# Keys split beside the state space, first attention strips loaded in its tail, two output banks, and a short ending for the last attention tile

## The chip, the cores and the metric

The kernel runs on one core of one Trainium2 chip. The metric is the device time of one execution in microseconds (us). The program is one decoder layer with four phases that run one after the other; between two phases all engines meet at a barrier.

## What is computed

The layer takes x, eight sequences of 256 tokens with 512 features (2048 tokens), and a context of the same shape. The reference, cut to what matters:

```python
x = x + mamba2(layernorm(x))            # in_proj, conv of 4 taps, silu, chunked state space,
                                        # gate, group norm, out_proj: 32 heads of 128
def xattn(q, k, v):                     # q = layernorm(x), k = v = context
    qh = q.reshape(b * 8, 32, 512)      # a "head" is 32 tokens; the 512 features attend
    kh = k.reshape(b * 8, 32, 512)
    vh = v.reshape(b * 8, 32, 512)
    qk = einsum('bdm,bdn->bmn', qh, kh) / sqrt(32)
    return einsum('bmn,bcn->bcm', softmax(qk), vh)
x = x + xattn(layernorm(x), ctx, ctx)
x = x + moe_ffn(layernorm(x))           # 4 experts, token i goes to expert i % 4
```

All is float32. The kernel gets near that accuracy by splitting an operand into a high part, rounded to the matmul format fp32r, and a low part, what is left. Each product then takes three matmuls (high·high, high·low, low·high).

## The kernel before

**Phases.** `state_inputs` (to about 330 us), `state_space` (to about 1663 us), `cross_attention` (to about 1998 us), `experts`. Semaphores order the engines within a phase; each engine's instructions stand in the order of the code, and the DMAs of one queue are issued in order by the engine SP (SyncE). A wait that SP has to make holds all that SP issues after it.

**State space.** There are 128 steps, in 16 rounds `g` of 8 steps `s`, and a tail of 6 steps. A step takes one head of one chunk of 512 tokens: TensorE projects it into bank `b_hs`, ScalarE and VectorE make the convolution and the activation (`xs`), TensorE turns it (`b_turn`), projects the gate (`b_gate`) and multiplies the decays (`b_y`), VectorE makes `hf`, ScalarE and GpSimd split it in `h_hi` and `h_lo`, GpSimd sums squares in `sqsum`. Of every four heads a chunk is projected out: `project` makes one 128-token tile `i` of it in one step, 12 matmuls into the single bank `b_out`, and VectorE adds it to `acc` (`add`, L1102). The plan `EARLY`/`TILES` puts two such tiles in step 0, none in step 6 and one in each other step. In steps 2 and 6 `statistics` sums `sqsum` over the channels with tiny matmuls (L877) into a few columns of `b_hs[1]`; VectorE reads these (`vare`, L1144). The next projection into `b_hs` waits for that read (`vare_ok`), and `project` waits for the add of the tile before (`acc_ok`).

**Weights.** They are loaded to `raw` (four slots) by SP and split by ScalarE and GpSimd in steps 0, 1, 5, 6 and 7. Steps 2, 3 and 4 have no splits. SP's step begins with `load_decay`, which waits until ScalarE has used up an older row (`fall_ok`), then come the weights.

**Tail of the state space.** It also prepares tiles 0 and 1 of the attention: SP loads two query tiles (L859) and two key tiles (L862); ScalarE and GpSimd split the keys (L1035, L1083), VectorE does the statistics of the query rows in tail step 2 (L1170 to L1175) and normalises them in tail step 3 (L1179), ScalarE and GpSimd split them (L1038, L1089), and SP stores the parts to DRAM (L867). The last projections go to `b_out`, `b_gate`, `b_turn` and `b_out`.

**Attention.** There are 16 tiles of 128 tokens, four to a round. The parts in DRAM come back as *strips*: three DMAs for the keys and three for the queries of a tile (`strips`, L1309), each 32 partitions by 4 by 512, which stack high, high and low parts in `stack[w]`. A tile k goes through: 16 score matmuls with a maximum each (L1453 on TensorE, L1622 on VectorE, two banks `b_s`), the transposed scores (L1466), the exponentials (L1557 on ScalarE), values and sums (L1479, L1490). In step k the queries and keys of tile k + 2 are normalised and split (`high`, `low`) and stored. The sums are inverted by way of DRAM: store the few sums (L1335), load them spread over 128 partitions (L1340), reciprocal (L1613), store (L1346), load each inverse to 32 partitions (L1353); then GpSimd multiplies and adds the residual (`scale`, L1421 and L1426) and SP stores the tile (L1386).

## Time and profile before

| | us |
|---|---|
| median of 3 runs | 2174.16 (2173.77 to 2178.09) |
| the profiled execution's own time | 2172.05 |
| its span, first to last instruction | 2170.3 |
| TensorE busy | 2029.4 (94% of the span) |
| VectorE, ScalarE, GpSimd busy | 1465.9, 1258.8, 886.8 |
| mean granted TensorE clock | 0.971 of full |

The profile is of one execution. A row of the timeline has the start, the length, the engine, the line, the operation and its tiles; in brackets stands how long the engine had been idle before and what released it. "PE" is TensorE's matmul, "PEld" its weight load, "SPq" and "ACTq" the issue of a DMA by SyncE or ScalarE, "DVE" VectorE, "POOL" GpSimd. Matmuls are pipelined and their ends are modelled.

### The profile page before, as it was taken

The numbers are of one execution on the slowest core, as the hardware profiler recorded it, in microseconds if no ns is written. First come the engines' busy times: TensorE is split into PE (matmuls) and PEld (weight loads), VectorE is DVE, ScalarE is ACT, GpSimd is POOL, SyncE is SP. The second block draws the span as 40 slices with busy tenths as digits, with TensorE's granted clock in tenths as the row PEclk, the third lists the DMA queues.
The fourth block names the chain that finished last, engine by engine and source line by source line (L and its number), as shares of the span: only waits on it lengthen the run. The fifth ranks groups of instructions, "written<-read, shape, count | busy, mean of one in ns | idle before, by whom it ended". The sixth has DMA issues, their size and how long they took to land. (4 is left out here: it accounts for less than half of the span.)

```text
span 2170.3 us, 28737 instructions
## 1 busy us (share of the span) xinstructions
PE 2029.4 (94%) x9864; PEld 1545.8 (71%) x9864; DVE 1465.9 (68%) x2205; ACT 1258.8 (58%) x2499; POOL 886.8 (41%) x691
## 2 busy tenths in 40 slices
PE   5898978999999999999999999999996899995898
PEld 4676867888888888888888888888884333331677
DVE  5787866777766776777776776777674777761653
ACT  3455547566666665665665765765661577774432
POOL 1233333453553543543553543644543123321542
PEclk9999999999999999999999999999998799998899
DMA  4142224131232221235421223221214768853433
GB/s 159 51 151 76 85 96 150 54 83 55 58 101 88 60 77 56 63 127 160 122 73 44 74 81 91 81 66 46 84 44 119 207 188 226 221 158 93 147 94 101
DMA packets 197839, 222.97 MB, mean 103 GB/s; under 512 B 17984, under 2 KB 124608, under 8 KB 197440
## 3 DMA queue, kind: packets, MB, share of 16 engines
q1 hardware_dynamic: 197264, 220.36, 34.5%
q8 instruction: 80, 1.31, 0.3%
q10 hardware_dynamic: 432, 0.79, 0.2%
q14 instruction: 63, 0.52, 0.1%
HBM read 176.53 MB, written 44.56 MB: 102 GB/s over the span
## 5 line engine op out<-in xcount | busy, mean ns | idle before, releaser
L1114 DVE SCALAR_TENSOR_TENSOR s_cb<-b_hs,convp,s_cb 128x510 f32<-128x510 f32 (+2 forms) x384 | 286.8, 747 | 328.0 <-ACT s_cb L995 317.8
L1064 POOL TENSOR_TENSOR s_h_lo<-s_hf,s_h_hi 128x512 fp32r<-128x512 f32 x128 | 170.1, 1329 | 399.0 <-ACT s_h_hi L1004 398.8
L995 ACT ACTIVATE s_cb<-b_hs,convp 128x512 f32<-128x512 f32 x128 | 99.3, 776 | 327.0 <-PE b_hs L173 319.3
L1622 DVE TENSOR_REDUCE x_mx<-x_b_s 128x1 f32<-128x512 f32 x256 | 168.3, 685 | 86.6 <-PE x_b_s L1453 86.2
L983 ACT ACTIVATE s_lm<-s_csl,cs 128x128 f32<-128x128 f32 x512 | 199.8, 390 | 0.0
L1557 ACT ACTIVATE x_pt<-x_b_t 128x512 f32<-128x512 f32 x256 | 148.6, 597 | 75.4 <-PE x_b_t L1466 71.7
L1049 POOL TENSOR_TENSOR s_w_lo<-s_raw,s_w_hi 128x512 fp32r<-128x512 f32 x64 | 98.9, 1565 | 144.5 <-ACT s_w_hi L964 144.5
L897 PE MATMUL s_b_out<-s_o_hi,s_h_hi 128*128 128x512 f32 x504 | 149.5, 419 | 6.8 <-DVE acc L1102 6.8
L940 PE MATMUL s_b_y<-s_lm,s_xt 128*128 128x256 f32 x512 | 152.3, 379 | 0.0
L1453 PEld LDWEIGHTS x_b_s<-x_stack_k,x_stack_q 96*128 96x128 f32 x256 | 51.3, 201 | 136.2 <-DVE x_mx L1622 103.8
L1453 PE MATMUL x_b_s<-x_stack_k,x_stack_q 96*128 96x512 f32 x256 | 123.6, 491 | 24.8 <-DMA x_stack_k<-key_hi 13.8
L1049 POOL TENSOR_TENSOR s_o_lo<-s_raw,s_o_hi 128x512 fp32r<-128x512 f32 x64 | 85.2, 1345 | 132.7 <-ACT s_o_hi L973 132.7
L1164 DVE TENSOR_TENSOR s_lm<-s_lm,s_cbt 128x768 f32<-128x768 f32 x128 | 138.1, 1079 | 0.9 <-ACT s_lm L1027 0.9
L897 PE MATMUL s_b_out<-s_o_lo,s_h_hi 128*128 128x512 f32 x504 | 136.4, 392 | 0.0
L897 PE MATMUL s_b_out<-s_o_hi,s_h_lo 128*128 128x512 f32 x504 | 135.7, 391 | 0.0
L1018 ACT ACTIVATE s_xs<-s_cb 128x512 f32<-128x512 f32 x128 | 80.7, 631 | 82.9 <-DVE s_cb L1114 82.9
L1078 POOL TENSOR_TENSOR s_sqsum<-s_sqsum,s_sq 128x512 f32<-128x512 f32 x96 | 123.5, 1286 | 0.0
L897 PEld LDWEIGHTS s_b_out<-s_o_lo,s_h_hi 128*128 128x128 f32 x504 | 95.1, 189 | 22.1
L1027 ACT ACTIVATE s_lm<-s_lm 128x768 f32<-128x768 f32 x128 | 108.4, 847 | 4.1
L897 PEld LDWEIGHTS s_b_out<-s_o_hi,s_h_lo 128*128 128x128 f32 x504 | 94.6, 188 | 21.8
L1102 DVE SCALAR_TENSOR_TENSOR acc<-s_b_out,s_rstd,acc 128x512 f32<-128x512 f32 x126 | 94.3, 748 | 22.5 <-PE s_b_out L897 22.5
L1137 DVE SCALAR_TENSOR_TENSOR s_sg<-s_sg,s_b_gate 128x512 f32<-128x512 f32 x128 | 87.2, 681 | 32.2 <-ACT s_sg L1023 32.2
(250 smaller groups left out, 5085.1 us busy)
## 6 DMA issues: line engine op xcount, KB each, us to landing
s_csl<-decay_rows SPq DMA_DIRECT2D x128, 256.0 KB, 3.7
s_raw<-in_winT SPq DMA_DIRECT2D x124, 256.0 KB, 4.2
s_raw<-in_woutT SPq DMA_DIRECT2D x64, 256.0 KB, 4.2
cbt_rows<-b_cbt SPq DMA_DIRECT2D x16, 768.0 KB, 4.1
s_cbt<-cbt_rows SPq DMA_DIRECT2D x32, 384.0 KB, 5.1
b_raw<-in_winT SPq DMA_DIRECT2D x36, 256.0 KB, 4.9
x_stack_q<-query_hi SPq DMA_DIRECT2D x32, 256.0 KB, 5.9
m_raw<-in_gu SPq DMA_DIRECT2D x32, 256.0 KB, 3.1
```

The source lines that it names most:

```text
L897: mm = pe.matmul(out_bank(s, tail)[:, :], a[:, q, j, t], b[:, j, :], start=(m == 0 and j == 0), stop=(m == 2 and j == HPG - 1))
L940: pe.matmul(b_y[:, t:t + S], xt[:, s2 % 2, 2 * b, :], lm[:, s2 % 2, b, 0:S], start=(b == 0), stop=False, skip_group_check=True)
L983: act.activation(lm[:, s1 % 2, b, c * P:(c + 1) * P], csl[:, s1 % 4, at:at + P], ACT.Relu, bias=col, scale=-1.0).then_inc(fall_ok, 1)
L1027: act.activation(m, m, ACT.Exp, scale=-1.0).then_inc(exp_ok, 1)
L1049: pool.tensor_tensor(w, src, hi.bitcast(F32), ALU.subtract).then_inc(lo_ok, 1)
L1064: pool.tensor_tensor(h_lo[:, s2 // HPG, s2 % HPG, :], hf[:, s2 % 2, :], h_hi[:, s2 // HPG, s2 % HPG, :].bitcast(F32), ALU.subtract).then_i ...
L1078: pool.tensor_tensor(sqsum[:, :], sqsum[:, :], sq[:, :], ALU.add).then_inc(sum_ok, 1)
L1114: dve.scalar_tensor_tensor(out=o, in0=two(b_hs[s % 2][:, :])[:, :, 0:S - d], scalar=sh.convp[:, bass.ds(j, 1), CTAPS - 1 - d], in1=o, op0= ...
L1164: dve.tensor_tensor(m, m, cbt[:, s1, :], ALU.mult).then_inc(m_ok, 1)
L1453: pe.matmul(b_s[m % 2][:, :], stack[0][0:PK, s, i, j * P:(j + 1) * P], stack[1][0:PK, s, i, :], start=True, stop=True).then_inc(s_ok, 1)
L1557: act.activation(pt[:, i, h, :], bank(m)[:, :], ACT.Exp, scale=SCALE).then_inc(exp_ok, 1)
L1622: dve.tensor_reduce(mx[:, j, i:i + 1], b_s[m % 2][:, :], AX_X, ALU.max).then_inc(max_ok, 1)
```

## The change

1. **Two shared regions.** `sh.first` and `sh.second` are kept from `state_inputs` to the end of the attention. The first holds `x_hi`, `x_lo` and later the stack of keys. The second holds the second half's parts in `state_inputs`, then `w_hi` and `cbt` of the state space, and later the stack of queries.
2. **Banks.** The state space has two banks `b_out[i % 2]` and a bank of its own for `b_var`. `project` now waits for the add of the tile before the previous one. `in_proj` no longer waits for `vare_ok`; `statistics` waits for it instead of for the convolution. The ring of `xs` goes from 4 to 3.
3. **Keys.** In steps 2 and 4 of each of the 16 rounds half a key tile (128x256) is split: SP loads it in steps 0 and 3, ScalarE copies it at the end of the step, GpSimd subtracts at the end of its step, SP stores both parts in steps 3 and 5. The key splits leave the attention and the tail.
4. **Tail.** The query statistics move from tail step 2 to tail step 0, normalising from 3 to 1. After the last gate projection SP issues the 12 strips of key tiles 0 to 3; after the query parts are stored, the 6 strips of query tiles 0 and 1. SP ends the phase when all 18 have landed.
5. **Last attention tile.** VectorE inverts `ssum` itself, in two halves of 256 columns; GpSimd multiplies and adds by halves, and SP stores by halves.

```diff
+LOW = (2, 1)
+READY = (2, 4)
+def strip(eng, sh, w, t, c):
+    of = (sh.d_q, sh.d_k)[w][int(c == LOW[w])][t * P:(t + 1) * P, :].rearrange("(h p) e -> p h e", p=XD)
+    return eng.dma_start(sh.stack[w][XD * c:XD * (c + 1), t % 4, :, :].bitcast(F32), of)
 # state_space
+    KEYS = (2, 4)
+        kpart = sb("kpart", [P, 2, E // 2], F32)
-        b_gate, b_turn, b_y, b_out = ps("b_gate"), ps("b_turn"), ps("b_y"), ps("b_out")
+        b_gate, b_turn, b_y, b_out = ps("b_gate"), ps("b_turn"), ps("b_y"), [ps("b_out0"), ps("b_out1")]
-        b_var = b_hs[1][:, 0:NT]
+        b_var = ps("b_var")[:, 0:NT]
 # SP, in a step
+                    if s - 1 in KEYS:
+                        u, at = key_part(g, s - 1)
+                        sp.wait_ge(klo_ok, u + 1)
+                        for part in range(2):
+                            sp.dma_start(sh.d_k[part][at], kpart[:, 1 - part, :]).then_inc(k_st, 16)
+                    if s in (0, 3):
+                        u, at = key_part(g, KEYS[s // 3])
+                        after(sp, k_st, 32 * u)
+                        sp.dma_start(kpart[:, 0, :], sh.d_ctx[at]).then_inc(k_ld, 16)
 # SP, behind the last step
-                sp.wait_ge(fall_ok, NFALL * NS * R)
+                sp.wait_ge(gate_ok, NS * R)
+                sp.wait_ge(k_st, 32 * 2 * R)
+                for t in range(READY[1]):
+                    for c in range(PARTS):
+                        strip(sp, sh, 1, t, c).then_inc(strip_ld, 16)
...
+                sp.wait_ge(m_ok, NS * R)
+                sp.wait_ge(part_st, 32 * nx)
+                for t in range(READY[0]):
+                    for c in range(PARTS):
+                        strip(sp, sh, 0, t, c).then_inc(strip_ld, 16)
+                sp.wait_ge(strip_ld, 16 * PARTS * sum(READY))
 # TensorE
-                    pe.wait_ge(conv_ok, 3 * k)
+                    after(pe, vare_ok, u)
-                        if stats(g, s - 1, first) is not None:
-                            pe.wait_ge(vare_ok, stats(g, s - 1, first) + 1)
-                    after(pe, acc_ok, NT * u + i - (min(s - 2, 2) if tail and s > 2 else 0))
+                        after(pe, acc_ok, NT * u + i - 1)
 # ScalarE and GpSimd, in a step
+                        if s in KEYS:
+                            act.wait_ge(k_ld, 16 * (u + 1))
+                            act.activation(kpart[:, 1, :].bitcast(F32R), kpart[:, 0, :], ACT.Copy).then_inc(khi_ok, 1)
+                    if not tail and s in KEYS:
+                        pool.wait_ge(khi_ok, u + 1)
+                        pool.tensor_tensor(a.bitcast(F32R), a, kpart[:, 1, :], ALU.subtract).then_inc(klo_ok, 1)
 # VectorE
-                    if tail and nx and s == 2:
+                    if tail and nx and s == 0:
 # cross_attention: VectorE, then GpSimd, behind the last step
+                for i in range(2):
+                    c = slice(i * E // 2, (i + 1) * E // 2)
+                    dve.reciprocal(rsum[:, p, c], ssum[:, p, c]).then_inc(recip_ok, 1)
+                for i in range(2):
+                    pool.wait_ge(recip_ok, LAST + i + 1)
+                    pool.tensor_tensor(o[:, p, c], pv[:, p, c], rsum[:, p, c], ALU.mult).then_inc(scaled_ok, 1)
+                    pool.wait_ge(scaled_ok, LAST + i + 1)
+                    pool.tensor_tensor(o[:, p, c], o[:, p, c], sh.acc[:, LAST - HT, c], ALU.add).then_inc(o_ok, 1)
```

VectorE in the tail of the state space, before. `s_hf` is what becomes the last heads' output, `s_x_stats` the statistics of the query rows, `s_vare` the variances of the state space.

```order
L1102 SCALAR_TENSOR_TENSOR acc<-s_b_out,s_rstd,acc 128x512
L1154 SCALAR_TENSOR_TENSOR s_hf<-s_xs,dskip,s_b_y 128x512
L1159 TENSOR_TENSOR s_hf<-s_hf,s_sg 128x512
L1102 SCALAR_TENSOR_TENSOR acc<-s_b_out,s_rstd,acc 128x512
L1144 TENSOR_SCALAR s_vare<-b_hs 128x4
L1102 SCALAR_TENSOR_TENSOR acc<-s_b_out,s_rstd,acc 128x512
L1170 BN_STATS s_x_stats<-s_raw 128x6 x2
L1173 BN_AGGR s_x_mv<-s_x_stats 128x2 x2
L1175 TENSOR_SCALAR s_x_vare<-s_x_mv 128x2
L1102 SCALAR_TENSOR_TENSOR acc<-s_b_gate,s_rstd,acc 128x512
L1179 TENSOR_SCALAR s_raw<-s_raw,s_x_mv,s_x_rstd 128x512 x2
```

And the same place in the changed kernel:

```order
L1139 SCALAR_TENSOR_TENSOR acc<-s_b_out,s_rstd,acc 128x512
L1207 BN_STATS s_x_stats<-s_raw 128x6 x2
L1210 BN_AGGR s_x_mv<-s_x_stats 128x2 x2
L1212 TENSOR_SCALAR s_x_vare<-s_x_mv 128x2
L1191 SCALAR_TENSOR_TENSOR s_hf<-s_xs,dskip,s_b_y 128x512
L1196 TENSOR_TENSOR s_hf<-s_hf,s_sg 128x512
L1139 SCALAR_TENSOR_TENSOR acc<-s_b_out,s_rstd,acc 128x512
L1216 TENSOR_SCALAR s_raw<-s_raw,s_x_mv,s_x_rstd 128x512 x2
L1181 TENSOR_SCALAR s_vare<-s_b_var 128x4
```

The query statistics now stand ahead of the last head's `s_hf`, and normalising ahead of `s_vare`.

SP from the end of the state space to the first matmul of the attention, before (`x_rows` on the right is the DRAM tensor of the rows, `key_*` and `query_*` the parts in DRAM):

```order
L859 DMA s_raw<-x_rows 128x512 x2
L862 DMA s_csl<-in_ctx 128x512 x2
L867 DMA key_hi<-s_csl 128x512
L867 DMA query_hi<-s_raw 128x512
L867 DMA query_lo<-s_raw 128x512
L776 UNCONDITIONAL_BRANCH
L1313 UNCONDITIONAL_BRANCH
L1309 DMA x_stack_q<-query_hi 32x4x512 x2
L1309 DMA x_stack_q<-query_lo 32x4x512
L1321 DMA x_rows_q<-x_rows 128x512
L1321 DMA x_rows_k<-in_ctx 128x512
L1309 DMA x_stack_k<-key_hi 32x4x512
```

and in the changed kernel (`first_region` is the stack of keys, `second_region` that of queries):

```order
L888 DMA s_raw<-x_rows 128x512 x2
L186 DMA first_region<-key_hi 32x4x512
L186 DMA first_region<-key_lo 32x4x512
L186 DMA first_region<-key_hi 32x4x512 x2
L897 DMA query_hi<-s_raw 128x512
L897 DMA query_lo<-s_raw 128x512
L186 DMA second_region<-query_hi 32x4x512 x2
L186 DMA second_region<-query_lo 32x4x512
L796 UNCONDITIONAL_BRANCH
L1350 UNCONDITIONAL_BRANCH
L1358 DMA x_rows<-x_rows 128x512 x2
L1405 DMA x_vt<-in_ctxT 128x4x128
```

The strips stand ahead of the branch that ends the phase instead of behind it, and the key rows are gone from the attention. (Rows that only repeat are left out of both.)

GpSimd over steps 2 to 5 of a round, before (`s_sqsum<-s_hf` is the first head of a chunk):

```order
L1064 TENSOR_TENSOR s_h_lo<-s_hf,s_h_hi 128x512
L1072 TENSOR_TENSOR s_sqsum<-s_hf 128x512
L1064 TENSOR_TENSOR s_h_lo<-s_hf,s_h_hi 128x512
L1078 TENSOR_TENSOR s_sqsum<-s_sqsum,s_sq 128x512
L1064 TENSOR_TENSOR s_h_lo<-s_hf,s_h_hi 128x512
L1078 TENSOR_TENSOR s_sqsum<-s_sqsum,s_sq 128x512
L1049 TENSOR_TENSOR s_o_lo<-s_raw,s_o_hi 128x512 x2
```

and now:

```order
L1099 TENSOR_TENSOR s_h_lo<-s_hf,s_h_hi 128x512
L1107 TENSOR_TENSOR s_sqsum<-s_hf 128x512
L1118 TENSOR_TENSOR s_kpart<-s_kpart 128x256
L1099 TENSOR_TENSOR s_h_lo<-s_hf,s_h_hi 128x512
L1113 TENSOR_TENSOR s_sqsum<-s_sqsum,s_sq 128x512
L1099 TENSOR_TENSOR s_h_lo<-s_hf,s_h_hi 128x512
L1113 TENSOR_TENSOR s_sqsum<-s_sqsum,s_sq 128x512
L1118 TENSOR_TENSOR s_kpart<-s_kpart 128x256
L1084 TENSOR_TENSOR s_o_lo<-s_raw,s_o_hi 128x512 x2
```

Two subtractions of 128x256 have come in, behind the work of steps 2 and 4.

## Rows read from the trace of the kernel before

**Rows 1.** Windows, state space: us, busy (x) of PE, PEld, DVE, ACT, POOL, PEclk, DMA, GB/s

```profile
345.00:1625.00 1280.00, 1268.06 (x6171) 1060.31 (x6170) 910.56 (x1274) 817.57 (x1715) 613.32 (x463) 1.00 0.27 79
```

**Rows 2.** Waits, 345 to 1625 us: engine, line, what for, us, times, longest

```profile
ACT s_cb L995 <- PE b_hs L173: 319.3, 92, 4.9
...
PE s_b_out L897 <- DVE acc L1102: 5.6, 14, 0.5
PE b_hs L173 <- DVE s_vare L1144: 5.6, 16, 0.3
```

**Rows 3.** Timeline of one round, ScalarE and GpSimd

```profile
1418.25 0.78 ACT L995 ACTIVATE s_cb<-b_hs,convp 128x512 f32<-128x512 f32 x1 [4.85 <-PE b_hs L173]
...
1438.26 0.78 ACT L995 ACTIVATE s_cb<-b_hs,convp 128x512 f32<-128x512 f32 x1 [3.98 <-PE b_hs L173]
...
1429.63 1.29 POOL L1064 TENSOR_TENSOR s_h_lo<-s_hf,s_h_hi 128x512 fp32r<-128x512 f32 x1 [7.72 <-ACT s_h_hi L1004]
...
1447.07 2.57 POOL L1049 TENSOR_TENSOR s_o_lo<-s_raw,s_o_hi 128x512 fp32r<-128x512 f32 x2 [4.89 <-ACT s_o_hi L973]
```

**Rows 4.** Line L1164 on VectorE: length in ns, least/median/most

```profile
L1164 DVE TENSOR_TENSOR s_lm<-s_lm,s_cbt x128: 948/952/2046, 340.1 to 1640.1; 128x768 f32<-128x768 f32 x128
```

**Rows 5.** Timeline, tail of the state space to the first attention matmul

```profile
1631.59 1.20 PE L897 MATMUL s_b_out<-s_o_hi,s_h_hi 128*128 128x512 f32 x4 [1.18 <-DVE acc L1102]
...
1642.76 0.75 DVE L1154 SCALAR_TENSOR_TENSOR s_hf<-s_xs,dskip,s_b_y 128x512 f32<-128x512 f32 x1 [0.56 <-PE s_b_y L942]
...
1650.12 2.52 POOL L1083 TENSOR_TENSOR s_csl<-s_csl 128x512 fp32r<-128x512 f32 x2
...
1653.75 1.28 DVE L1170 BATCH_NORM_STATS2 s_x_stats<-s_raw 128x6 f32<-128x512 f32 x2
...
1655.28 0.17 DVE L1175 TENSOR_SCALAR s_x_vare<-s_x_mv 128x2 f32<-128x2 f32 x1
...
1660.70 0.46 SPq L867 DMA_DIRECT2D query_lo<-s_raw  x1
1661.27 0.75 DVE L1102 SCALAR_TENSOR_TENSOR acc<-s_b_out,s_rstd,acc 128x512 f32<-128x512 f32 x1 [1.97 <-PE s_b_out L897]
1664.40 0.80 SPq L1309 DMA_DIRECT2D x_stack_q<-query_hi  x2
...
1675.02 1.19 PE L1453 MATMUL x_b_s<-x_stack_k,x_stack_q 96*128 96x512 f32 x2 [13.79 <-DMA x_stack_k<-key_hi]
```

**Rows 6.** DMA issues, 1630 to 1700 us: count, KB each, median us to landing

```profile
x_stack_q<-query_hi SPq DMA_DIRECT2D x6, 256.0 KB, 6.1
...
query_lo<-s_raw SPq DMA_DIRECT2D x2, 256.0 KB, 2.4
```

**Rows 7.** Windows as in rows 1, start of the attention

```profile
1664.00:1670.00 6.00, 0.00 (x0) 0.00 (x0) 0.00 (x0) 0.00 (x0) 0.52 (x1) 0.60 0.74 166
1670.00:1675.00 5.00, 0.00 (x0) 0.01 (x1) 0.00 (x0) 0.00 (x0) 0.00 (x0) 0.50 1.07 251
...
1700.00:1705.00 5.00, 5.00 (x20) 2.90 (x19) 3.60 (x6) 3.28 (x6) 1.28 (x1) 0.72 0.00 0
```

**Rows 8.** Timeline, VectorE in the first attention step

```profile
1685.06 1.29 DVE L1622 TENSOR_REDUCE x_mx<-x_b_s 128x1 f32<-128x512 f32 x2 [0.29 <-PE x_b_s L1453]
```

**Rows 9.** Waits, 1698 to 1970 us

```profile
PEld x_b_t L1466 <- ACT x_pt L1557: 4.0, 5, 0.8
```

**Rows 10.** Timeline, end of the attention

```profile
1983.46 0.60 ACT L1544 ACTIVATE x_ssum<-x_b_sum 128x512 f32<-128x512 f32 x1 [0.26 <-PE x_b_sum L1490]
...
1984.30 1.26 POOL L1426 TENSOR_TENSOR x_o<-x_o,acc 128x512 f32<-128x512 f32 x1
...
1995.09 0.34 SPq L1386 DMA_DIRECT2D x_rows<-x_o  x1
1998.37 0.39 SPq L1728 DMA_DIRECT2D m_x<-x_rows  x1
```

**Rows 11.** Line L1613 on VectorE: length in ns

```profile
L1613 DVE RECIPROCAL x_rfew<-x_few x16: 241/243/253, 1744.1 to 1987.3; 128x16 f32<-128x16 f32 x16
```

217 lines of the change are left out of this document (110 added, 107 removed).

## The prediction

> **What bounds the kernel now.** I read the windows by stage first, then the waits of each stage, then the timeline where two phases meet. In the state space TensorE is busy for 1268.06 of 1280.00 us at full clock [rows 1], so the stage costs what TensorE has to do, and 11.9 us of idle is all that can be taken out there without taking out matmuls. The waits say where it lies: 5.6 us for VectorE's add to the single output bank and 5.6 us for VectorE's read of the variances [rows 2]. The other engines wait for TensorE there: ScalarE 319.3 us at the start of its steps [rows 2]. At the seam between state space and attention TensorE stands still: its last projection ends as VectorE's last add begins at 1661.27, and its next matmul starts at 1675.02, held by the strips [rows 5]. The third place is the end of the attention: TensorE is done when ScalarE reads the sums at 1983.46, and the next phase's first load is issued at 1998.37 [rows 10]. Sums, inverses and the scaled tile pass one after the other there, nothing covers them, and the experts cannot start.
>
> **Part 1, banks.** The second output bank removes the wait for the add: `project` now needs an add that lies one tile further back, and that one ended a step earlier (in step 0, half a step). Worth 5.6 us. A bank of its own for the variances removes the other wait, 5.6 us. Since TensorE's own instructions are the bound, each us of removed wait should shift all behind it: **-11.2 us**. It can't be more than the 11.9 us of idle. It is less if another wait is late next: candidates are VectorE's `xs` for the turn and `m` for `b_y`, but no such wait stands in rows 2, and ScalarE's wait of 3 to 5 us per step says that the other engines have room. The lower end is 0. The smaller ring of `xs` costs nothing: the wait that it sharpens is for work that VectorE has done a step before, in its own order.
>
> **Part 2, keys beside the state space.** Per round two ScalarE copies and two GpSimd subtractions of 128x256. A GpSimd instruction of 128x512 takes 1.29 us [rows 3], so half is about 0.65 us; for the copy, about half of ScalarE's 0.6 us for a 512-column copy [rows 10]. They stand where both engines wait: ScalarE idles 4.85 us behind step 2 and 3.98 us behind step 4, GpSimd 7.72 and 4.89 us at its two places [rows 3]. So **0 us**. If that cover were gone it would be 32 x (0.3 + 0.65) = 30 us. SP gets two kinds of waits. In steps 3 and 5 it waits for `klo_ok`, and behind that stand the next decay row and, in step 6, the weights. GpSimd finishes the part some 3.5 us into the next step, and SP's next step is in any case held by `load_decay` until ScalarE is through that step; so the wait ends before the one that would follow. In step 3 it waits also for its own two stores (about 2.4 us by the nearest row [rows 6]); the key load then has the rest of a 10 us step. I take 0.
>
> One thing in the trace speaks against it. VectorE's 128x768 product takes 952 ns in the median but up to 2046 ns [rows 4], so something holds it at times. The Trainium skill (SBUF — State Buffer, "Who interferes with whom") says that a VectorE instruction with two SBUF inputs and a GpSimd instruction that reads SBUF exclude each other for the whole instruction. The spread in the trace agrees with it. By that rule 32 more GpSimd instructions could hold VectorE for up to 21 us, and if TensorE felt all of it the sum would be 21 us worse; by the waits it feels none. I go by the waits.
>
> **Part 3, tail of the state space.** TensorE no longer waits 1.18 us for the add at 1631.59. VectorE gets the query statistics ahead of the last head: from 1653.75 to 1655.45 they take 1.7 us, of which 0.56 us is idle before 1642.76 [rows 5]; so 1.14 us are added to the chain that leads to `hf`, `sqsum`, the variances and the last four projections. The two cancel, and the last add stays near 1661.3. What changes is the order on GpSimd: the query low parts take the place of the key ones, from 1650.12 to 1652.64 [rows 5]. SP needs about 0.8 us more to issue the four stores, and the last lands 2.4 us behind its issue [rows 6], at about 1655.4. Then six strips are issued, the last at 1657.8, with the landing of 6.1 us [rows 6] at 1663.9; by volume, 6 x 256 KB at 251 GB/s [rows 7] is 6.3 us from 1655.5 plus a latency, which says the same. The 12 key strips start at the last gate projection, some 15 us earlier, and 3.1 MB at that rate need 12.5 us, so they are out of the way.
>
> Before, the phase ended with the last store, 1660.70 + 2.4 = 1663.1, and SP's next DMA came at 1664.40: the barrier is 1.3 us. Now 1663.9 + 1.3 = 1665.2, and with 0.3 us for the first weight load the first matmul starts at 1665.5 where it was 1675.02: **-9.5 us**. Bounds: the phase can't end before VectorE's add (1662.0 + 1.3 + 0.3 = 1663.6, -11.4 us); and if a strip takes as long as the last ones did at the crowded start, 9.7 us (an estimate: first matmul less the issue of the third key strip), it is 1669.1, -5.9 us.
>
> **Part 4, attention between its ends.** The copy and the subtraction of the keys are gone, and 768 KB of traffic per tile. TensorE is the bound; it waited for ScalarE's exponentials 4.0 us in all [rows 9]. A part of that goes: **-1 us**, between 0 and -4.
>
> **Part 5, last tile.** Before, from the end of the sums' copy at 1984.06 to the store at 1995.09 it took 11.0 us. Now VectorE inverts two halves of 256 columns. The trace has only 16 columns, 243 ns [rows 11], against 0.17 us for two columns of another instruction [rows 5]: 5 ns a column, or 1.5 us a half. If all of the 243 ns went by the column it would be 3.9 us a half; if the column cost 1 ns, 0.4 us. With 1.5 us the inverses are there at 1985.6 and 1987.1. GpSimd is busy with the tile before until 1985.56 [rows 10]; four halves of 0.65 us end at 1988.4, so the inverses are hardly on the path. The last store is issued at about 1988.5, **-6.6 us**; with 3.9 us a half it would be 1993.2, -1.9 us.
>
> **Sum.** 11.2 + 9.5 + 1 + 6.6 = 28.3 us off the profiled execution's 2172.05, which makes 2143.8. The median of the three runs lies 2.1 us above the profiled one, so against it I write 2174.16 - 28.3 = 2145.9, rounded to **2146 us**.
>
> **Rivals.**
>
> *The clock stays up (faster).* The granted clock is 0.60 of full in the mean of 1664 to 1670 and 0.50 from then on; only in 1700 to 1705 does it rise, to 0.72 in the mean [rows 7]. So TensorE ran the first one and a half attention steps at 1.2 GHz, and VectorE waited 0.29 us for each pair of maxima [rows 8]. A mean of 0.60 in 6 us is 1.2 us at full rate, so it fell at about 1665.2, when TensorE had stood still for some 4 us, and the gap is now about that long. If it does not fall, some 13 pairs gain 0.29 us each: -3.7 us, 2142 us. Against it: in that step TensorE has little to do besides, and at 1.2 GHz it did not recover for 27 us. The Trainium skill (TensorE: Matmul & The Clock Gate, "What's actually happening") says that idleness throttles the array and sustained work releases it, with which the trace agrees.
>
> *The removed waits come back as others (less gain).* TensorE saves 11.2 us on paper, but the turn then waits for `xs`, or the statistics for `sqsum`. Without part 1 it is -17.1: 2157 us. For it: in steps 1 and 5 GpSimd has two weight splits to do ahead of `sqsum`. Against it: ScalarE's waits for TensorE.
>
> *The strips hold the phase as long as they held the first matmul.* If the query strips land at 1672 instead of 1664, part 3 gives nothing: 2155.5 us. Only a DMA queue still full of key strips could do it, and these have 14 us.
>
> *The key work is on the path (slower).* Place: behind steps 2 and 4 of each round. Mechanism: GpSimd's subtraction blocks VectorE's two-input products, which delays `m` or `xs`, and TensorE waits. One collision costs up to 2.046 - 0.948 = 1.1 us [rows 4]; 32 x 1.1 = 35 us makes 2181 us. It decides from 28.3 / 32 = 0.88 us a part. Against it: VectorE is busy only 910.56 of 1280 us [rows 1], and its slack lies in each step.
>
> **Chances.** The forecast 0.58, the clock 0.14, the waits that come back 0.12, the strips 0.07. The key work has 0.09: 0.05 for slower, 0.04 for a price near 0.9 us a part, which ends within 0.2% of before. A difference below 0.2%, 4.3 us, can't be told from none here. So faster 0.91, same 0.04, slower 0.05. The bounds of the terms reach from -34 us (11.9 + 11.4 + 4 + 7) to about -15 (waits half gone, 5.9, 0, 1.9). The range 2138 to 2159 takes these, the clock and the waits that come back, and leaves out the last two cases, 0.16.
>
> **What would show it.** In the changed profile: no wait of `b_out` for `acc` and none of `b_hs` for `vare` in the state space, and a stage shorter by about 11 us with TensorE as busy; ScalarE still waiting for TensorE before steps 3 and 5; the first attention matmul 9 to 10 us closer to the last projection than before (13.79 us of idle down to about 4), with the last strips landing near the last add; the clock in the first attention steps; from the sums' copy to the last store about 4.4 us instead of 11.0. It would be wrong if TensorE shows a new wait in each round, if the query strips land late, or if the reciprocal takes far more than 1.5 us a half.

## The result, and the profile after

The changed kernel takes **2137.77 us**, the median of four runs (2133.61 to 2141.03), against 2173.97 us for the kernel before beside it: ratio 0.983, 95% interval 0.981 to 0.986. That is 36.2 us less where 28.3 were forecast, and 0.2 us below the range that was given. The direction and three of the five parts came out as reckoned; the fourth part is too small to be seen. One term was too small by 6.7 us, and the runs below are mostly about that one.

The profiled execution has a span of 2133.8 us (before: 2170.3). Cut at instructions that both kernels have, the spans differ so; the starts are taken from the timelines:

| stretch | before | after | difference | forecast |
|---|---|---|---|---|
| start to the first turn (`s_b_turn`) | 327.27 | 326.09 | -1.2 | 0 |
| first turn to last turn of the state space | 1302.54 | 1284.65 | **-17.9** | -11.2 |
| last turn to first attention matmul | 45.21 | 36.23 | -9.0 | -9.5 |
| to the copy of the last sums | 308.44 | 308.35 | -0.1 | -1 |
| to the experts' first load | 14.91 | 8.53 | -6.4 | -6.6 |
| to the end | 171.93 | 169.95 | -2.0 | 0 |

The first and the last line are not the change's: kernels below that touch nothing there show 323.1 to 328.2 and 169.9 to 172.4 us. The attention varies too, from 307.1 to 310.8 us among kernels whose attention is the same as before or after the change.

**The state space.** The windows of the profile after, in the columns of [rows 1]:

```profile
345.00:1605.00 1260.00, 1258.83 (x6163) 1055.80 (x6162) 915.46 (x1272) 825.58 (x1741) 640.88 (x494) 1.00 0.31 90
```

TensorE's idle time is down to 1.17 us. The waits of the profile after from 345 to 1610 us, in the columns of [rows 2]:

```profile
ACT s_cb L1029 <- PE b_hs L178: 300.3, 91, 4.5
...
DVE acc L1139 <- PE s_b_out L933: 12.3, 30, 0.4
DVE s_vare L1181 <- PE s_b_var L912: 4.5, 24, 0.2
...
PE s_b_var L912 <- POOL s_sqsum L1113: 1.2, 1, 1.2
```

Neither of TensorE's waits of [rows 2] is left, and ScalarE still waits for TensorE before its steps, as forecast. But 11.2 us of removed waits made the stretch 17.9 us shorter. The timeline says how. A projection behind the turn, first in the kernel before, at a place like each round's:

```profile
1383.66 0.60 PE L921 MATMUL s_b_turn<-ident,s_xs 128*128 128x128 f32 x4
...
1384.77 1.20 PE L897 MATMUL s_b_out<-s_o_hi,s_h_hi 128*128 128x512 f32 x4 [0.51 <-DVE acc L1102]
```

and in the kernel after:

```profile
1610.74 0.60 PE L955 MATMUL s_b_turn<-ident,s_xs 128*128 128x128 f32 x4
1611.10 1.17 PE L933 MATMUL s_b_out<-s_o_hi,s_h_hi 128*128 128x512 f32 x4
```

From start to start it is 1.11 us with the stall and 0.36 without: the stall cost 0.75 us and is shown as 0.51. The four turns are "busy" for 0.60 us, though the next matmul can start 0.36 us behind their first. The shown end is the end of a pipelined instruction, and the 0.24 us in which it overlaps the next one are lost in a stall as well, but are not counted as idle. Ahead of the inner projection it is the same with smaller numbers: 1.30 us from the statistics' start (1369.53) to `b_hs` (1370.83) before, 0.81 after (1599.81 to 1600.62), so 0.49 us lost where 0.35 was shown. Measured from turn to turn, six of the eight steps of a round are equal in both kernels to 0.02 us; the step with the statistics fell from 8.63 to 8.15 us, the one with the early add from 13.38 to 12.72 in the mean. There are 16 of the first and 14 of the second (in the first round the step with the early add takes 12.7 us in both kernels), so the two waits were worth 7.7 + 9.3 = 17.0 us.

The other 0.9 us is the clock, less 0.3 us elsewhere. In the first round's statistics step TensorE ran partly at 1.2 GHz in the kernel before and at full clock in this profile, 11.29 against 9.59 us, some 1.2 us more than the wait. Windows there (columns as in [rows 1]), before and after:

```profile
376.00:379.00 3.00, 3.00 (x9) 2.33 (x9) 1.00 (x2) 2.94 (x6) 2.11 (x2) 0.60 0.23 74
...
375.00:378.00 3.00, 3.00 (x16) 2.48 (x16) 1.46 (x2) 2.94 (x6) 2.02 (x2) 1.00 0.34 86
```

That isn't the change's: runs 7 to 12 below have the same rounds as the changed kernel and take 11.2 us in this step, and their stretch from first to last turn is 1285.8 to 1286.1 us.

**The seam.** Timeline of the profile after, SyncE's strips, VectorE's last add and the first attention matmul:

```profile
1633.98 0.45 SPq L897 DMA_DIRECT2D query_lo<-s_raw  x1
...
1636.59 0.80 SPq L186 DMA_DIRECT2D second_region<-query_hi  x2
...
1638.86 0.43 SPq L186 DMA_DIRECT2D second_region<-query_lo  x1
...
1641.90 0.75 DVE L1139 SCALAR_TENSOR_TENSOR acc<-s_b_turn,s_rstd,acc 128x512 f32<-128x512 f32 x1 [1.97 <-PE s_b_turn L933]
1646.93 0.81 SPq L1358 DMA_DIRECT2D x_rows<-x_rows  x2
...
1646.97 1.19 PE L1498 MATMUL x_b_s<-first_region,second_region 96*128 96x512 f32 x2 [5.11 <-PEq L2016]
```

The idle time before the first attention matmul went from 13.79 us [rows 5] to 5.11. The last strip is issued at 1638.86 and SyncE's next DMA 8.1 us later; less the barrier of 1.3 us that leaves 6.8 for its landing (reckoned: 6.1). VectorE's last add was done at 1642.65, so it is the strips that end the phase, as forecast (run 9 has fewer of them and comes earlier).

**The end.** Timeline of the profile after:

```profile
1955.32 0.60 ACT L1586 ACTIVATE x_ssum<-x_b_sum 128x512 f32<-128x512 f32 x1 [0.26 <-PE x_b_sum L1535]
...
1955.95 3.36 DVE L1702 RECIPROCAL x_rsum<-x_ssum 128x256 f32<-128x256 f32 x2 [7.30 <-ACT x_ssum L1586]
...
1957.88 0.72 POOL L1484 TENSOR_TENSOR x_o<-x_pv,x_rsum 128x256 f32<-128x256 f32 x1 [0.82 <-DVE x_rsum L1702]
...
1963.85 0.38 SPq L1773 DMA_DIRECT2D m_x<-x_rows  x1
```

Two inversions in 3.36 us, so 1.7 us each, and GpSimd waits for the first one for 0.82 us.

### The profile page after: what moved, and what is told of

The parts are those of the page before. It is cut to its first block and busy times, and to the rows that moved or that the text cites. A ratio compares the mean times of both kernels' runs of the same rounds, so it can differ in the third digit from the quotient of the medians.

```text
span 2133.8 us, 28788 instructions
## 1 busy us (share of the span) xinstructions
PE 2018.0 (95%) x9864; PEld 1540.2 (72%) x9864; DVE 1477.3 (69%) x2206; ACT 1260.6 (59%) x2515; POOL 896.7 (42%) x709
## 5 line engine op out<-in xcount | busy, mean ns | idle before, releaser
L1084 POOL TENSOR_TENSOR s_w_lo<-s_raw,second_region 128x512 fp32r<-128x512 f32 x64 | 98.9, 1565 | 129.8 <-ACT second_region L998 129.8
L1498 PEld LDWEIGHTS x_b_s<-first_region,second_region 96*128 96x128 f32 x256 | 51.2, 200 | 127.2 <-DVE x_mx L1661 104.1
L1498 PE MATMUL x_b_s<-first_region,second_region 96*128 96x512 f32 x256 | 123.6, 491 | 16.2 <-DVE x_mx L1661 11.1
L1201 DVE TENSOR_TENSOR s_lm<-s_lm,second_region 128x768 f32<-128x768 f32 x128 | 138.2, 1080 | 0.9 <-ACT s_lm L1061 0.9
L178 PE MATMUL s_b_gate<-first_region,first_w_hi 128*128 128x512 f32 x512 | 135.3, 406 | 0.0
L178 PE MATMUL s_b_gate<-first_region,second_region 128*128 128x512 f32 x512 | 132.2, 400 | 0.0
L178 PE MATMUL b_hs<-first_region,second_region 128*128 128x512 f32 x512 | 128.6, 393 | 2.7 <-POOL s_w_lo L1084 2.7
L178 PE MATMUL b_hs<-first_region,first_w_hi 128*128 128x512 f32 x512 | 126.8, 390 | 0.0
```

What stands on the lines that cost most here:

```text
L178: mm = pe.matmul(bank[:, :], w[:, k, :], x[:, k, t], start=(i == 0 and k == 0), stop=(i == 2 and k == KT - 1))
L1084: pool.tensor_tensor(w, src, hi.bitcast(F32), ALU.subtract).then_inc(lo_ok, 1)
L1201: dve.tensor_tensor(m, m, cbt[:, s1, :], ALU.mult).then_inc(m_ok, 1)
L1498: pe.matmul(b_s[m % 2][:, :], stack[0][0:PK, s, i, j * P:(j + 1) * P], stack[1][0:PK, s, i, :], start=True, stop=True).then_inc(s_ok, 1)
```

## Experiments

The stretches below are cut as in the table. The kernel before was run beside each group of kernels, with medians of 2171.2 to 2172.1 us; the changed kernel was not, so "above the changed kernel" is against the 2137.77 us above, and the stretches carry the argument. Runs 2, 3 and 6 to 11 are two executions each, the stretches those of one.

**1. The banks alone.** The edits of the change's item 2 on the kernel before, without the rest:

```diff
-        b_gate, b_turn, b_y, b_out = ps("b_gate"), ps("b_turn"), ps("b_y"), ps("b_out")
+        b_gate, b_turn, b_y, b_out = ps("b_gate"), ps("b_turn"), ps("b_y"), [ps("b_out0"), ps("b_out1")]
-        b_var = b_hs[1][:, 0:NT]
+        b_var = ps("b_var")[:, 0:NT]
...
```

> The kernel before with nothing but the banks: two banks for the projections' output, a bank of its own for the variances, and the waits that go with them. Theory A (each stall costs TensorE more than the idle time that its rows show, since a matmul's shown end lies behind the point at which the next one could have started): the full stretch of the state space, first turn to last gate projection, becomes 18.2 us shorter, 9.3 in the step pairs with the wait for the add and 9.0 in those with the wait for the variances, and up to 1.2 us more in the tail; the total falls by 18 to 20 us. Theory B (the idle rows are the price, 11.2 us, and the other 7 us of the changed kernel come from its other parts, the keys beside the state space or the shared regions): the stretch falls by 11.2, the total by 11 to 12.5 us.

Measured: 2152.9 us in the median of four, ratio 0.992 (0.990 to 0.993), 18.3 us less than before. First to last turn 1283.90 us, 18.6 less; the two steps are 8.15 and 12.73 us. Theory A: the banks alone give all of it, and the stretch has nothing from the keys or the regions.

**2. One output bank again**, in the changed kernel:

```diff
-        b_gate, b_turn, b_y, b_out = ps("b_gate"), ps("b_turn"), ps("b_y"), [ps("b_out0"), ps("b_out1")]
+        b_gate, b_turn, b_y, b_out = ps("b_gate"), ps("b_turn"), ps("b_y"), ps("b_out")
...
-                        after(pe, acc_ok, NT * u + i - 1)
+                    after(pe, acc_ok, NT * u + i - (min(s - 2, 2) if tail and s > 2 else 0))
```

> The changed kernel with the single output bank of before and its wait for the add; the bank for the variances stays. Theory A: the steps in which the projections follow the turn are 0.62 us longer each, 9.3 us over 15 rounds, with some 0.4 us of it shown as idle; with the tail's wait of 1.18 us back, the total is 9.3 to 10.5 us above the changed kernel, some 2147. Theory B: 5.6 + 1.2 = 6.8 us above it, 2144 to 2145.

Measured: 2159.9 us, 22 above the changed kernel, and neither theory has that. First to last turn it is 1304.73 us, 2.2 **longer** than before any change. The step with the early add takes 13.8 to 14.0 us in 14 of 15 rounds and 15.3 in one, where it took 13.3 to 13.5. Waits of this run, 345 to 1610 us:

```profile
PE s_b_out L932 <- DVE acc L1138: 14.6, 15, 2.3
```

So the two waits don't simply add up. Either the key work makes the add later, or TensorE only gets to the add sooner.

**3. The variances in the inner projection's bank again**, in the changed kernel, the two output banks kept:

```diff
-        b_var = ps("b_var")[:, 0:NT]
+        b_var = b_hs[1][:, 0:NT]
...
```

> The changed kernel with the variances in the bank of the second inner projection again, so that this waits for VectorE's read; the two output banks stay. Theory A: the steps with the statistics are 0.56 us longer, 16 times, so 9.0 us, 2146 to 2147 in all, while the idle rows show only about 5.6. Theory B: 5.6 us, 2143.

Measured: 2147.3 us; first to last turn 1293.54, 8.9 above the changed kernel, 7.7 of it the price of the wait (8.63 us in the step with the statistics, 16 times 0.48) and the rest the lower clock in the first round; the rows show

```profile
PE b_hs L178 <- DVE s_vare L1183: 5.2, 15, 0.3
```

Theory A again: 5.2 us shown, 7.7 lost.

**4. A bank for the variances alone**, on the kernel before, with the waits that go with it, to tell apart what run 2 left open:

```diff
-        b_var = b_hs[1][:, 0:NT]
+        b_var = ps("b_var")[:, 0:NT]
...
```

> The kernel before with only a bank of its own for the variances; the single output bank and its wait for the add stay. In the run with one output bank the wait for the add had grown from 0.6 to 1.3 us a round, as if TensorE, freed of one stall, ran into the next. Theory C (the two waits are one debt: VectorE's add of step 0 comes at a time that TensorE's earlier arrival doesn't change): the step with the statistics becomes 0.49 us shorter and the step with the add about as much longer (13.38 to some 13.9 us), and the state space stays within 1.5 us of before. Rival (the waits add up, and it was the key work beside the state space that made the wait grow): the step with the add stays at 13.38 us and the state space is 7.7 to 9 us shorter, the total about 2163.

Measured: 2169.5 us in the median of eight runs, ratio 0.9991 (0.998 to 1.000): nothing that can be told from no change. The step with the statistics fell to 8.16 us and the one with the add rose to 13.8 to 14.0 us (15.4 in the first round); first to last turn it is 1302.8 us against 1302.54. Theory C. The stall on the variances was hidden behind the stall on the add: TensorE saves 0.49 us a round and then waits as much longer for an add that comes when it comes. Run 2 has the same 13.8 to 14.0 us, so the key work adds nothing there that comes back each round: of the 1.9 us between the two stretches, 1.5 are run 2's single step of 15.3 us, whose cause is open.

**5. Why the add is late: one reordering on GpSimd**, on the kernel before. In step 7 the two weight splits stand behind the work on the head:

```diff
-                    if not tail:
+                    if not tail and s != 7:
                         for kind, t, gg in splits(g, s, last):
                             split(kind, t, gg)
...
+                    if not tail and s == 7:
+                        for kind, t, gg in splits(g, s, last):
+                            split(kind, t, gg)
```

The place in the kernel before, timeline of GpSimd, VectorE and TensorE in one round:

```profile
1298.48 3.68 POOL L1049 TENSOR_TENSOR first_w_lo<-s_raw,first_w_hi 128x512 fp32r<-128x512 f32 x2
...
1298.99 2.04 DVE L1164 TENSOR_TENSOR s_lm<-s_lm,s_cbt 128x768 f32<-128x768 f32 x1
...
1300.95 0.74 DVE L1102 SCALAR_TENSOR_TENSOR acc<-s_b_out,s_rstd,acc 128x512 f32<-128x512 f32 x1
...
1301.74 1.19 PE L897 MATMUL s_b_out<-s_o_hi,s_h_hi 128*128 128x512 f32 x4 [0.35 <-DVE acc L1102]
```

> The kernel before with one reordering on GpSimd: in step 7 of each round the two weight splits stand behind the work on the head (h_lo, sqsum) instead of ahead of it; banks and waits as before. Theory D (why the add is late: VectorE's 128x768 product takes 2.04 us instead of 0.95 just there, because GpSimd's split runs at the same time, and the add stands behind it): the product takes 0.95 us in all rounds, the add begins 1.1 us earlier, TensorE's wait for the single output bank goes without a second bank, and the state space is about 9.3 us shorter. Rival (the add is late because ScalarE's exponentials are, or GpSimd's work only moves the collision onto the next VectorE product): the wait stays at 0.6 us a round or shifts to the turn, and the state space is within 2 us of before or longer.

Measured: 2161.6 us in the median of three, ratio 0.996 (0.993 to 0.999); first to last turn 1293.41, **9.1 less** than before. The step with the add takes 12.73 us, as with two banks. VectorE's products of the same line, grouped, in this run:

```profile
L1167 DVE TENSOR_TENSOR s_lm<-s_lm,s_cbt 128x768 f32<-128x768 f32 x124 | 117.8, 950 | 0.0
```

Mean 950 ns, none above 0.96 us, where 15 of 123 took up to 2.05 us before. A part of the collisions has only moved: `xs` is now stretched 6 times instead of 2, by 6.1 us in all, which TensorE doesn't feel. Theory D: the wait for the single bank was made by one collision a round, and it can be paid for with a bank or removed by three moved lines.

**6. The key work five times over**, in the changed kernel:

```diff
+                            for i in range(4):
+                                act.activation(kpart[:, 1, :].bitcast(F32R), kpart[:, 0, :], ACT.Copy).then_inc(amore_ok, 1)
+                                act.wait_ge(amore_ok, 4 * u + i + 1)
...
+                        for i in range(4):
+                            pool.tensor_tensor(a, a, kpart[:, 1, :], (ALU.subtract, ALU.add)[i % 2]).then_inc(kmore_ok, 1)
+                            pool.wait_ge(kmore_ok, 4 * u + i + 1)
```

> The changed kernel with the key work five times over: four more ScalarE copies and four more GpSimd operations of 128x256 on each of the 32 half key tiles (subtract, add, subtract, add, which leave the tile as it was). Theory that this work lies beside TensorE: ScalarE gets 1.2 to 1.6 us and GpSimd 2.6 us more in steps in which they waited 4.0 to 4.9 and 4.9 to 7.7 us, so the state space stays within 1 us of the changed kernel's. Rival (GpSimd's work holds VectorE's two-input products, and TensorE feels it): 128 more such operations at up to 0.65 us each, up to 83 us more; at only 0.1 us each 13 us more, with VectorE's 128x768 product above its 0.95 us in many rounds and new waits of TensorE for m or xs.

Measured: 2151.4 us, from executions of 2155.25 (the profiled one) and 2147.57; first to last turn 1301.47, 16.8 above the changed kernel. The theory's "within 1 us" fell, but most of the 16.8 us doesn't come back each round. Only one step does, the one with the statistics, with 8.29 to 8.33 us instead of 8.15 in 12 of 15 rounds: 2.0 us in all. The first round takes 8.9 us more, 6.7 of them in its statistics step (16.25 us), and a single step in the eighth round 5.9 more (15.94 us). Waits of this run, 345 to 1610 us:

```profile
PE s_b_var L913 <- POOL s_sqsum L1117: 4.4, 1, 4.4
PE s_b_out L934 <- issue: 2.8, 1, 2.8
PE s_b_turn L956 <- DVE s_xs L1175: 1.9, 2, 1.5
```

Ahead of the single step ScalarE had waited for weights of the output projection:

```profile
962.04 0.72 ACT L1005 ACTIVATE s_raw<-s_raw,normw 128x512 f32<-128x512 f32 x1 [5.00 <-DMA s_raw<-in_woutT]
```

Behind both waits the granted clock fell to 1.2 GHz for some us, which is the rest of their price. SyncE waits for the key parts ahead of the weights, so the later parts may have held these loads; no run shows that.

The rival's mechanism is there, at a small price: in this run 51 of 124 products of 128x768 are stretched, by 38 us in all (after: 15, 16 us), and 36 of the `xs` products by 16.5 us (after: 20, 8.4 us; before: 1, 0.7 us). So the key work of the change does hold VectorE, for some 8 us, and its cover takes that up: run 1, without keys, has the same steps of 8.15 and 12.73 us. At five times the work the cover still takes up nearly all of it in the rounds that repeat; what breaks is the first round and one late load.

**7. The strips issued in the attention again**, in the changed kernel:

```diff
-                for t in range(READY[1]):
-                    for c in range(PARTS):
-                        strip(sp, sh, 1, t, c).then_inc(strip_ld, 16)
...
+                strips(sp, 0, 0)
                 load_rows(0, 2)
```

> The changed kernel with the strips issued at the start of the attention as before, key and query tile 0 first; banks, keys and the rest of the tail as changed. Theory (the strips' landing is what the first matmul waits for): the phase then ends 1.3 us behind VectorE's last add, and the first matmul comes 10.6 us behind that, as before the change; idle 12 to 13 us before it instead of 5.11, and the total 7 to 8 us above the changed kernel. Rival (the seam became shorter because the key rows and stores left the tail's queue, not by the earlier strips): idle at most 2 us more.

Measured: 2145.9 us, 8.1 above the changed kernel. Last turn to first attention matmul 43.97 us, 7.7 more, with

```profile
PE x_b_s L1490 <- DMA second_region<-query_lo: 11.3, 1, 11.3
```

Of the 7.7 us, 1.6 come from VectorE's last add, which ends 33.5 us behind the last turn instead of 31.9, as TensorE ran longer at the lower clock in this tail. With the strips issued early the same lateness costs nothing: run 8 has its last add as late, and its first attention matmul at 35.94 us.

**8. The last tile by way of DRAM again**, in the changed kernel:

```diff
 # VectorE, and likewise one step more on SyncE and GpSimd
-                straight(step, NS, ROUNDS, 2)
...
-                for i in range(2):
-                    c = slice(i * E // 2, (i + 1) * E // 2)
-                    dve.reciprocal(rsum[:, p, c], ssum[:, p, c]).then_inc(recip_ok, 1)
+                straight(step, NS, ROUNDS, 3)
```

> The changed kernel with the last tile's sums inverted by way of DRAM, as for all the other tiles. Theory: from the copy of the last sums to the first load of the next phase it takes 14.9 us again instead of 8.5, so 6.4 us more in all, about 2144. Rival (the end is set by GpSimd's tile before the last or by the stores): less than 2 us more.

Measured: 2148.5 us, 10.7 above the changed kernel, of which only the end is the edit's: 14.96 us from the last copy to the experts' load instead of 8.53, so 6.4. The rest is the spread of the start and the attention (328.15 and 310.90 us).

**9. The seam once more**, in the changed kernel: query statistics ahead of the gate on VectorE, first query low part ahead of `rstd` on GpSimd, and one query tile's strips instead of two:

```diff
-                for t in range(READY[0]):
+                for t in range(1):
                     for c in range(PARTS):
                         strip(sp, sh, 0, t, c).then_inc(strip_ld, 16)
...
```

> The changed kernel with three more edits at the seam: the query statistics stand ahead of VectorE's work on the gate in tail step 0, where it is idle for 2.6 us; GpSimd makes the first query low part ahead of the last rstd; and only query tile 0's three strips are waited for, tile 1's are issued in the first attention step. Theory (after the change the six query strips hold the seam: the last is issued at 1638.9, lands at about 1645.6, and VectorE's last add has been done since 1642.65): now the last add decides, 1.1 us earlier than before, so the first attention matmul comes 3 to 4 us earlier, 35.5 to 36.2 us becoming 32 to 33 behind the last turn, and the total is 3 to 4 us below the changed kernel, some 2134. Rival (three strips take as long as six, since their time is latency, or tile 1's strips come too late for the second step): less than 1 us gained.

Measured: 2135.8 us. Last turn to first attention matmul 33.12 us, 3.1 less than the changed kernel, so the theory's term; the total's 2.0 us less lie inside the spread of the changed kernel's four executions. The last add ends 1.1 us earlier, as forecast, but it does not decide yet: SyncE's next DMA comes 2.3 us behind its end, and 1.1 us in run 7, where no strip is waited for. So three strips still hold the phase, by about 1 us.

**10 and 11. TensorE kept at work across the seam**, and in the first attention step too:

```diff
...
+                for _ in range(12):
+                    pe.matmul(b_y[:, :], h_hi[:, 1, 0, 0:P], o_hi[:, 0, :], start=True, stop=True)
...
+                    if k == 0:
+                        pe.matmul(b_sum[:, :], stack[0][0:PK, s, i, j * P:(j + 1) * P], stack[1][0:PK, s, i, :],
+                                  start=True, stop=True)
```

> The changed kernel with idle work for TensorE: 9 matmuls of 512 columns ahead of the last statistics of the tail (an idle stretch of 3.2 us) and 12 behind the last projection (an idle stretch of 5.1 us); their results are not read. Theory E (the clock falls because TensorE stands still for some us, as both times in the trace): no fall in the tail, which is 1.6 us shorter there, and the attention begins at full clock. Then two ways: E1, the clock then stays up through the first attention step, and the maxima go at 1.29 us a pair instead of 1.58: some 3.7 us more, 2132 to 2133. E2, TensorE works only some 0.6 of each 1.29 us in that step, so the clock falls there anyway: at most 1 us of the 3.7. Rival (the clock falls whatever TensorE does there): nothing, or slower by the matmuls themselves, up to 2 us.

> As the kernel with idle work at the seam, and besides one matmul behind each of the 16 maxima of the first attention step, into a bank that the step doesn't use. Theory E1: no difference from the kernel without them, within 1 us. Theory E2: the clock stays up in the first step only with these, and the time is 2.5 to 3.7 us lower than without. Rival: the extra matmuls delay the maxima themselves, 16 times 0.3 us, up to 5 us slower.

The nine matmuls of the tail are not shown in the cut. Measured: 2140.6 and 2138.8 us, no gain. With the nine matmuls in the tail the clock stays at full there, and the last projection ends 29.55 us behind the last turn instead of 31.13, the forecast 1.6 us; but the strips hold the seam, and the first attention matmul comes at 36.17 us as before (36.23). Windows of run 10 (columns as in [rows 1]) over the seam, where the twelve took 2.8 us and left 3.90 idle:

```profile
1645.60:1647.60 2.00, 0.12 (x1) 0.00 (x0) 0.00 (x0) 0.00 (x0) 0.00 (x0) 1.00 0.86 167
1647.60:1649.60 2.00, 0.00 (x0) 0.01 (x1) 0.00 (x0) 0.00 (x0) 0.02 (x1) 0.70 0.00 0
1649.60:1653.60 4.00, 3.36 (x5) 1.35 (x5) 2.81 (x5) 0.00 (x0) 0.50 (x1) 0.50 0.64 195
```

Run 11, from the first attention matmul at 1648.43:

```profile
1648.43:1652.43 4.00, 4.00 (x10) 2.93 (x10) 2.88 (x5) 0.00 (x0) 0.48 (x1) 0.50 0.59 196
1656.43:1660.43 4.00, 3.81 (x13) 1.98 (x12) 4.00 (x7) 0.63 (x1) 1.28 (x1) 0.91 0.03 12
1660.43:1664.43 4.00, 1.81 (x6) 0.67 (x4) 3.35 (x9) 0.00 (x0) 0.00 (x0) 0.95 0.63 206
1664.43:1668.43 4.00, 2.37 (x7) 1.25 (x7) 3.68 (x6) 1.08 (x2) 0.00 (x0) 0.50 1.04 240
```

Here the second matmul of each maximum brought TensorE back to 2.4 GHz within 12 us, and after a stretch with little work it fell again. The whole attention is only 0.2 us shorter than in run 10. Full clock through the entire step was not reached, so what it would be worth stays open.

The attention did not begin at full clock in either run, so they don't decide between E1 and E2. Runs 9 and 12 do: they come to the attention behind 3.12 and 2.66 us of idle, with the clock still up. Run 12, the 4 us ahead of its first attention matmul at 1645.96 and the 8 behind:

```profile
1641.96:1645.96 4.00, 1.34 (x6) 0.79 (x6) 0.83 (x2) 0.00 (x0) 0.04 (x1) 1.00 0.43 83
1645.96:1649.96 4.00, 2.60 (x5) 0.93 (x5) 3.04 (x5) 0.00 (x0) 0.49 (x1) 0.77 0.70 190
1649.96:1653.96 4.00, 3.35 (x5) 1.43 (x5) 3.66 (x9) 0.00 (x0) 0.55 (x1) 0.50 0.85 203
```

The clock fell inside the first step, as E2 has it; in run 9 the mean of the same 4 us is 0.72.

**12. A version that beats both**: run 9, and the rows of ones filled in the tail of the state space instead of the attention. That VectorE's fill is on the path is seen in the profile after: each of the first four attention steps has one, and from one turn of the maxima to the next it takes 16.9, 19.6 and 20.6 us there, against 17.6 later.

```profile
1662.48 1.76 DVE L1693 MEMSET first_region<- 32x2048 f32 x1 [0.48 <-issue]
...
1665.02 0.80 PE L1498 MATMUL x_b_s<-first_region,second_region 96*128 96x512 f32 x1 [3.32 <-DVE x_mx L1661]
```

```diff
+                    for t in {2: (0, 1), 3: (2,), 4: (3,)}.get(s, ()) if tail else ():
+                        dve.wait_ge(gate_ok, NS * R)
+                        dve.memset(sh.stack[1][XD * PARTS:, t, :, :].bitcast(F32), 1.0)
...
 # cross_attention
-                        if first:
-                            dve.memset(stack[1][PK:, s, :, :].bitcast(F32), 1.0).then_inc(ones_set, 1)
```

> The changed kernel with the seam of the run with one query tile (it came 3.1 us earlier to the attention), and one thing more that the trace of the changed kernel shows: VectorE fills the 32 rows of ones of each of the four slots of the key stack in the first four attention steps, 1.77 us each and all of it on the path, as these steps take 19.3 to 20.7 us against 17.6 later. Since the stack's region is dead in the tail, the four fills now stand there, in VectorE's idle stretches of 4.3, 2.0 and 2.0 us between the last adds. Theory: steps 0 to 3 of the attention lose 1.7 us each, 6.8 us in all, the tail nothing; with the seam's 3.1 us the total is some 10 us below the changed kernel, 2128, and 44 below before (ratio 0.980). Rival 1 (those steps are long by the clock's relapses, not by the fills): less than 2 us from them, 2134. Rival 2 (the fills delay the last adds, and so the end of the phase): up to 1.5 us given back at the seam.

Measured: **2125.7 us**, median of five (2124.29 to 2127.62), ratio to before 0.979 (0.977 to 0.980), 12 us below the changed kernel. The attention takes 299.65 us; from turn to turn it is 15.8, 17.5 and 17.7 us, and then 17.6. That is 8.7 us less than in the profile after and 10.7 less than in run 9, where 6.8 were forecast for the fills. The clock is the likely rest. Behind a fill TensorE stood idle, and behind some of these the granted clock fell, as in the profile after at the third fill:

```profile
1698.97:1702.97 4.00, 2.33 (x15) 1.23 (x8) 3.82 (x5) 0.91 (x2) 0.00 (x0) 0.80 1.08 219
1702.97:1706.97 4.00, 4.00 (x22) 1.06 (x21) 2.13 (x6) 2.09 (x4) 0.18 (x1) 0.77 1.09 249
```

In this run it stays at 1.00 in all such windows from 28 us behind the first attention matmul on. So Rival 1 had a part in it, by way of the fills. The fills stand among the last adds, in the timeline of this run:

```profile
1639.52 1.76 DVE L1218 MEMSET first_region<- 32x2048 f32 x1 [0.48 <-issue]
1641.30 0.75 DVE L1144 SCALAR_TENSOR_TENSOR acc<-s_b_gate,s_rstd,acc 128x512 f32<-128x512 f32 x1
1643.34 0.75 DVE L1144 SCALAR_TENSOR_TENSOR acc<-s_b_turn,s_rstd,acc 128x512 f32<-128x512 f32 x1 [1.30 <-PE s_b_turn L933]
```

Each hides in an idle stretch, and last turn to first attention matmul is 32.63 us, not longer than in run 9. The fills were only possible because the change made the two phases share the region.

## Why the prediction was right, and where it was wrong

- **Part 1 is the step that failed**, in its size. "Worth 5.6 us" and "5.6 us" were the idle times of the rows, and "it can't be more than the 11.9 us of idle" made them the bound of the range as well. The stretch became 17.9 us shorter instead of 11.2. The wait for the add was worth 9.1 to 9.3 us (runs 1, 5), that for the variances 7.7 us (runs 1, 3). The idle time of a row counts from the shown end of a pipelined matmul, and the overlap that a stall also costs, 0.24 and 0.14 us each time in the two places above, is not in it.
- With the 17.0 us of the two waits in place of 11.2 the sum is 34.1, and the time 2140; with all 17.9 it is 2139. Both lie inside the range. That the median came out 0.2 us under it has a second reason, which is chance: the start and the experts were 3.2 us shorter in the profile, which is not the change's, while parts 3 to 5 gave 1.6 less than forecast.
- Part 1 also took the two waits as independent. Together they are, and the wait for the add gives its full price alone (run 5), but the bank for the variances alone gives nothing (run 4). The prediction named "less if another wait is late next" and looked for it at `xs` and `m`; the one late next was the other wait of the same row group. Its rival *the removed waits come back* is what that half of the edit alone would have done.
- The cause of the wait for the add was in [rows 4] and was read as a risk of the new key work only. The product takes up to 2046 ns because GpSimd's weight split runs beside it, once a round, right ahead of the add. The Trainium skill (SBUF — State Buffer, "Who interferes with whom") says that a VectorE instruction with two SBUF inputs contends with a GpSimd instruction that reads SBUF. Runs 5 and 6 agree: the product, which has two, keeps to 0.95 us once the split is moved, and more GpSimd work stretches more of them, 51 instead of 15. The estimate made from that rule for the key work, up to 21 us if TensorE felt all of it, was not reached: 8 us on VectorE, none on TensorE.
- **Part 2** held: no new wait of TensorE in the rounds. A half took GpSimd 0.74 us in the median (reckoned: 0.65) and ScalarE 0.40 (0.3). At five times the work the rounds that repeat lose 2 us in all, the first round and one late load 15 (run 6).
- **Part 3** held: -9.0 against -9.5 us. Its two terms that cancel are both there: the tail's last statistics start 17.72 us behind the last turn before, 16.29 with the banks alone (run 1) and 17.45 after, so -1.4 for the wait and +1.2 for the statistics of the query rows, reckoned -1.18 and +1.14. TensorE's last projection ends 31.13 us behind the last turn, against 31.42 before; this end varies, from 29.8 to 32.7 us among runs 1 to 8, with the length of the lower clock in the tail. The strips, their landing and the barrier came as reckoned, half a us late. Run 7 shows what issuing them early is worth, and run 9 that they hold the seam.
- **Part 4** gave 0.1 us instead of 1, which no run can tell from nothing.
- **Part 5** held: -6.4 against -6.6, run 8 the same. An inversion of 256 columns takes 1.7 us, reckoned 1.5.
- *The clock stays up* did not happen: granted 0.50 from the first attention matmul on, up again some 26 us later. It had fallen behind the 5.11 us of idle. Where the gap was short enough for the clock to stay up until the first matmul, it fell within the first step (runs 9 and 12). Its price of 3.7 us was never reached either (run 11). *The strips hold the phase* and *the key work on the path* did not happen.
- Chances: the range's low end rested on the 11.9 us of idle. With 17.0 from start to start it would lie some 5 us lower. The other bound is added up wrongly in the prediction: waits half gone, 5.9, 0 and 1.9 make -13.4 us, not "about -15", so its upper end would be 2161.

## What to carry to other kernels

Price a stall from start to start: the distance between two instructions with the stall, less the same distance where there is none. The idle time in a wait list was too small in both places here; on an engine with pipelined work take it as a lower bound of what the stall costs. Before taking out one of two waits on the same engine, ask whether the other's releaser depends on it; if it doesn't, the time only moves there. And ask what makes the awaited instruction late: here two GpSimd splits, moved behind the head's work of the same step, did what a second bank did.

## What the runs showed of the chip that was not expected

- Among VectorE's instructions of 512 and 768 columns in the rounds of the state space, only those whose two tensor inputs both lie in SBUF were ever stretched beside GpSimd, in the kernels before and after: the 128x768 product up to 2.05 us (median 0.95), `hf` by `sg` up to 1.43 (0.69), `xs` up to 1.48 (0.69). Those with one input in a bank (`acc`, the skip into `hf`, the turn's read) never took over 0.75 us in 119 to 126 records each. One instruction with a single tensor input was stretched too, in the tail: the normalising of the query rows (`s_raw<-s_raw,s_x_mv,s_x_rstd`, 128x512) took 0.54 us each before, and 1.34 and 1.49 us after, where it runs beside GpSimd's `h_lo` and `sqsum`. GpSimd loses time as well: 3.68 us for two splits beside the product, 2.53 elsewhere.
- The granted clock fell to 1.2 GHz behind the tail's idle stretch of 3.2 us, and the projection that follows took 4.4 us from start to start instead of 2.7. In the first attention steps of some runs it also fell again, to means of 0.57 to 0.80 in windows of 4 us, each time at one of VectorE's fills, where TensorE stood idle for over 1 us; in run 12, without the fills there, it didn't. These runs show steps of 20.7 us where others have 19.3, and that is most of the attention's spread of 307 to 311 us.
- A VectorE reciprocal took 1.7 us for 256 columns and 0.24 to 0.25 us for 16.
